# The causal mask for the row maxima: from matmuls to VectorE's reduction

### What does this kernel compute?

```python
q, k, v = x @ Wq, (x @ Wc) @ Wk, (x @ Wc) @ Wv        # split into 16 heads
scores = einsum('bhqd,bhkd->bhqk', q, k) / 4
scores = where(causal, scores, lowest)                # key after query: masked
attn = softmax(scores)
x = layernorm(x + (attn @ v) @ Wo + bo)
# each token goes to the one expert with the highest sigmoid(x @ router_w)
x = layernorm(x + prob * ((silu(x @ gate[e]) * (x @ up[e])) @ down[e]))
```

### What was edited?

The mask tile `causal` becomes 512 columns wide, zero but for its last 128 columns, which hold the old mask. The mask matmul goes. VectorE's reduction becomes one operation that adds the last w columns of `causal` to a score tile of w columns, writes the sum back into the tile in PSUM and takes the maximum. Units S0 and S1, which were reduced by one operation for two heads, take two. A `nop` stands behind the wait.

```diff
-        causal = sb("causal", [P, P], BF16)
+        causal = sb("causal", [P, T], BF16)
...
                             w = (qt + 1) * P
-                            nc.tensor.matmul(dst[:, 0:w], q_stack[0:KS, hh_, qt * P:w], k_stack[0:KS, hh_, 0:w],
-                                             start=True, stop=False)
-                            return nc.tensor.matmul(dst[:, qt * P:w], ident_b[:], causal[:], start=False, stop=True)
+                            return nc.tensor.matmul(dst[:, 0:w], q_stack[0:KS, hh_, qt * P:w], k_stack[0:KS, hh_, 0:w],
+                                                    start=True, stop=True)
...
                         dve.wait_ge(unit_ready, ready)
+                        apart(dve)
+
+                        def row_maxima(h, qt, at):
+
+                            w = (qt + 1) * P
+                            return V.tensor_tensor_reduce(pa[:, s, at:at + w], pa[:, s, at:at + w], causal[:, T - w:T],
+                                                          1.0, MASKED, ALU.add, ALU.max, row_max[:, h, qt:qt + 1])
+
                         if u < 2:
-                            V.tensor_reduce(row_max[:, 2 * u:2 * u + 2, 1], pa[:, s, :].rearrange("p (h t) -> p h t", h=2),
-                                            AX.X, ALU.max).then_inc(unit_read[s], 1)
+                            for j in range(2):
+                                last = row_maxima(2 * u + j, 1, j * 2 * P)
                         elif u < 6:
-                            V.tensor_reduce(row_max[:, u - 2, 2:3], pa[:, s, 0:3 * P], AX.X, ALU.max)
-                            V.tensor_reduce(row_max[:, u - 2, 0:1], pa[:, s, 3 * P:T], AX.X, ALU.max)\
-                                .then_inc(unit_read[s], 1)
+                            row_maxima(u - 2, 2, 0)
+                            last = row_maxima(u - 2, 0, 3 * P)
                         else:
-                            V.tensor_reduce(row_max[:, u - 6, 3:4], pa[:, s, :], AX.X, ALU.max).then_inc(unit_read[s], 1)
+                            last = row_maxima(u - 6, 3, 0)
+                        last.then_inc(unit_read[s], 1)
```

More of the change, by code:

```diff
@@ L1166, in _ @@
                                  base=0, channel_multiplier=1)
-            g_.affine_select(out=causal[:], in_=causal[:], pattern=[[-1, P]], compare_op=ALU.is_ge, fill=MASKED,
+            g_.affine_select(out=causal[:, T - P:T], in_=causal[:, T - P:T], pattern=[[-1, P]], compare_op=ALU.is_ge, fill=MASKED,
                              base=0, channel_multiplier=1)
```

### What did one profiled run look like?

The page is one execution under the profiler, slowest core; times in us unless marked ns, Lnnn a source line. Parts: engine busy times, 40 slices in busy tenths (PEclk is TensorE's granted clock), DMA queues, the critical chain, the costliest instruction groups (busy, mean ns, idle before and its releaser), DMA issues.

```text
span 423.2 us, 8382 instructions
## 1 busy us (share of the span) xinstructions
PE 358.1 (85%) x2290; PEld 220.5 (52%) x2291; DVE 265.7 (63%) x705; ACT 169.6 (40%) x329; POOL 147.9 (35%) x197
## 2 busy tenths in 40 slices
PE   0546998699986999887999987999889999999991
PEld 0434564345644665554656532566446666656661
DVE  8556969377796787796797974267633443434442
ACT  2111456357563457553555665524122222222120
POOL 8130154022642136731164235213522322333324
PEclk9968799799999799998999998999999999999998
DMA  4158437824565544468156444702411011110100
GB/s 150 66 193 253 137 105 232 247 59 139 184 200 175 164 132 170 164 209 234 42 174 176 152 151 153 238 23 84 143 52 32 29 37 49 47 46 27 39 8 0
DMA packets 38028, 52.00 MB, mean 123 GB/s; under 512 B 5101, under 2 KB 28784, under 8 KB 38000
## 3 DMA queue, kind: packets, MB, share of 16 engines
q1 hardware_dynamic: 35712, 47.04, 36.1%
q0 software_dynamic: 1872, 4.22, 2.8%
q10 hardware_dynamic: 416, 0.39, 0.3%
HBM read 33.46 MB, written 18.90 MB: 124 GB/s over the span
## 4 chain that ended last, share of the span: by engine, by line
PE 65%; SPq 11%; DVE 7%; DMA 5%; issue 5%; ACT 3%; POOL 3%; POOLq 0%; ACTq 0%; DVEq 0%
PE pa L546 18%; SPq L422 9%; PE pb L546 8%; PE pa L635 8%; PE pv L696 7%; PE pb L663 7%; PE pa L527 6%; DMA down<-qk_stacks 4%; PE pa L637 3%; PE pb L557 2%; PE pa L703 2%; ACT probs L845 2%; DVE region L1131 2%; PE pa L727 1%; PE pv L540 1%
## 5 line engine op out<-in xcount | busy, mean ns | idle before, releaser
L845 ACT ACTIVATE probs<-pb 128x512 f32<-128x512 f32 x160 | 89.9, 596 | 75.2 <-PE pb L663 74.7
L1178 POOL TENSOR_SCALAR_AFFINE_SELECT probs<-probs 128x512 f32<-128x512 f32 x64 | 40.0, 641 | 117.2 <-ACT probs L845 117.1
L635 PE MATMUL pa<-down 96*128 96x256 bf16 (+3 forms) x256 | 69.1, 328 | 10.2 <-DMA down<-qk_stacks 9.4
L663 PE MATMUL pb<-down 99*128 99x512 bf16 (+3 forms) x256 | 60.4, 313 | 7.9 <-DMA down<-maxT 4.4
L637 PE MATMUL pa<-causal,ident_b 128*128 128x128 bf16 x256 | 52.5, 236 | 0.0
L1192 POOL DMA_INDIRECT out_dram<-probs,zi x23 | 25.1, 1090 | 69.1 <-DVE probs L935 67.5
L696 PE MATMUL pv<-probs,vv 128*32 128x256 f32 (+3 forms) x512 | 44.9, 447 | 4.4 <-POOL probs L1178 4.3
L546 PE MATMUL pa<-gate,probs 128*128 x92 | 43.6, 597 | 2.4 <-ACT probs L801 1.8
L910 DVE TENSOR_TENSOR probs<-pa,probs 128x512 f32<-128x512 f32 x23 | 15.9, 690 | 47.2 <-PE pa L546 42.0
L635 PEld LDWEIGHTS pa<-down 96*128 96x128 bf16 x256 | 27.2, 106 | 34.7 <-issue 18.2
L546 PE MATMUL pb<-down,probs 128*128 x184 | 43.8, 381 | 1.5 <-ACT probs L807 1.5
(11 more groups left out here) (149 smaller groups left out, 515.2 us busy)
## 6 DMA issues: line engine op xcount, KB each, us to landing
qk_stacks<-part SPq DMA_DIRECT2D x96, 128.0 KB, 2.1
down<-qk_stacks SPq DMA_DIRECT2D x32, 384.0 KB, 4.6
gate<-L_ffn_gate_w_dram SPq DMA_DIRECT2D x8, 512.0 KB
up<-L_ffn_up_w_dram SPq DMA_DIRECT2D x8, 512.0 KB
down<-L_ffn_down_w_dram SPq DMA_DIRECT2D x8, 512.0 KB, 4.9
xs<-expert_rows SPq DMA_DIRECT2D x23, 129.0 KB, 2.0
x_in<-x_turned_dram SPq DMA_DIRECT2D x4, 512.0 KB, 5.6
xr<-L_attn_x_dram SPq DMA_DIRECT2D x4, 512.0 KB, 4.4
```

The lines of the kernel that those rows point to most:

```text
L635: nc.tensor.matmul(dst[:, 0:w], q_stack[0:KS, hh_, qt * P:w], k_stack[0:KS, hh_, 0:w], start=True, stop=False)
L663: return nc.tensor.matmul(pb[:, u % 2, col:col + w], k_stack[0:KM, hh_, kt * P:(kt + 1) * P], q_stack[0:KM, hh_, kt * P:T], start=True, st ...
L845: nc.scalar.activation(probs[:, u, :], pb[:, u % 2, :], ACT.Exp, scale=SCORE_SCALE)\
L1178: return g_.affine_select(out=view, in_=view, pattern=[[0, k] for k in blocks] + [[1, P]], compare_op=ALU.is_ge, fill=0.0, base=0, channel ...
```

### What were the times without the change?

| | before |
|---|---|
| time, median of 3 | 425.44 us (421.97 to 425.72) |
| the profiled execution: time, span | 424.92 us, 423.2 us |
| TensorE matmul busy | 358.1 us (85%) |
| VectorE busy | 265.7 us (63%) |
| ScalarE busy | 169.6 us (40%) |
| granted TensorE clock, mean | 0.952 of full speed |
| chain that ended last: TensorE, SyncE's sequencer, VectorE | 65%, 11%, 7% |
| chain that ended last: L635, L663, L637 (mask matmul) | 8%, 7%, 3% |

### What was expected?

TensorE was taken as the busier engine in the score stages, VectorE close behind. 425.4 us less 13 us gained on TensorE plus 10 us charged for VectorE made about 422 us, range 412 to 441 us.

### Faster or slower?

New time over old: 1.0101, so slower.

| | before | after |
|---|---|---|
| time, median of 4 | 425.58 us (421.97 to 425.83) | 428.74 us (428.39 to 428.88) |
| ratio | | 1.0101, 95% interval 1.0063 to 1.0138 |
| profiled execution: time, span | 424.92, 423.2 us | 428.39, 426.6 us |
| TensorE, VectorE busy | 358.1, 265.7 us | 353.3, 279.7 us |
| chain: TensorE, SyncE's sequencer, VectorE, issue | 65%, 11%, 7%, 5% | 49%, 14%, 11%, 10% |

What follows compares the result with a forecast made beforehand.

Steps and rivals of the forecast that it cites:

- 13 us gained on TensorE: Score tiles for the row maxima: removing 256 mask matmuls gains 12.7 us, their 3% of the span on the chain of waits.
- 10 us lost to VectorE: Score tiles: about 10 of VectorE's 22 us of added work reach the path, since bursts hold banks TensorE wants.
- An element-wise operation over a bank: VectorE, 512 elements of pa: 690 ns against 681 for the reduction; 256 operations at 9 ns more cost 2 us.
- 60 ns: VectorE's row maxima: estimated cost of the running maximum beside each element-wise result, so 15 us in all.
- The 22 us: VectorE's added work: 5 us for splitting 32 reductions, 2 us for 256 element-wise operations, 15 us for the running maximum.
- The way to a slower kernel: Score stages: a second small operation each time, VectorE gets about 47 us more and bounds; slower by over 1% had 0.34.
- The price of one matmul: TensorE at full clock: the next matmul starts 0.05 to 0.06 us after a mask matmul, about 15 us in all.
- VectorE's 46 us of idle time: VectorE between 55 and 255 us: idle time into which the 22 us of added work was said to fit.

### Why was the prediction wrong: the gain was counted as if no other engine stood close behind?

The prediction was 422 us, 13 us gained on TensorE less 10 us lost to VectorE. Measured was 428.74 us against 425.58, slower by 1.0% (by the ratio over all executions; so are the percentages below, with the medians beside them).

**The main cause.** VectorE's new operation costs more time than the removal of the mask matmuls gives. The operation alone, with the matmuls left in, made the kernel 1.76% slower (431.86 against 424.56 us, about 7.5 us). The removal alone, with the plain reductions, made it 0.64% faster (422.52 against 424.56 us, about 2.7 us), and 0.98% faster where the removal spared the prologue (419.85 against 425.14 us, about 4.2 us). With the whole change in the bodies only, the loss was 1.06% (428.98 against 425.14 us), against 1.01% with the change everywhere, so the bodies alone suffice to make it.

**What was right.** An element-wise operation over a bank takes the time of a reduction and a little more, and the running maximum was taken to add a small cost to each: 60 ns were put down, and by the pace of back-to-back units the whole new operation costs 0.05 us more (0.76 us against 0.67 us for a unit of two). The trace has a second instruction that reads the accumulator, 256 times, each of 0.14 us and beside the next operation. The Trainium skill says on the page "VectorE: DVE Perf Modes", section "Two Vector instructions with no wait between them", that an operation that also writes out its accumulator is two instructions. The trace agrees, with 256 of each.

The charge of 10 us to the path for VectorE was near the 7.5 us measured, but partly by luck: its work grew by 14.0 us and not by 22, and a larger part of it, about half, reached the path. The 22 us took the length of records for their price (157 ns fixed for each operation), while back to back the reductions of 384 and 128 columns, of 0.55 and 0.28 us, start 0.47 and 0.20 us apart. The way to a slower kernel that the prediction named, a whole small operation of 157 ns each time and about 442 us, did not come about: the second instruction is there but runs beside the next operation. The prediction does not work out the 442 us, which lie outside its own range.

**What failed.** The step that counted 12.7 us, the mask matmuls' 3% of the chain of waits, as "the gain if nothing else comes to bound", and put 13 us of it into the sum. With the removal alone it measured 2.7 to 4.2 us. The price of one matmul, 0.06 us at full clock, was right where TensorE was the bound: two score tiles of 512 columns took 0.55 us with their masks and 0.43 us without. But a share of the chain says what was waited for last, not how far behind the next engine is. Without the matmuls TensorE reaches a bank, an exponential or a masked tile sooner and waits there: in the trace of the kernel that lacks them in the bodies and reduces as before, its weight loads wait 3.3 us more for ScalarE, 4.6 us more for GpSimd and some 4 us more for VectorE between 55 and 250 us. (That execution was the fastest of seven; in the kernel without any mask matmul the three grow by 1.9, 1.3 and 3.2 us.) VectorE's row maxima, absent before from the chain of waits between 136 and 163 us, had 17% of the like stretch there, with no dearer operation yet. So the change loads an engine that the removal alone already brings forward. VectorE's 46 us of idle time between 55 and 255 us were a sum over stretches with and without score units; with the whole change the score matmuls waited 10.5 us for their banks, against 0.7 us. That these waits took the missing gain is read from the traces; no run took them away one by one, so the share of each stays open.

**The clock** took a part that is not settled. With 36 matmuls instead of 74 between 33 and 49 us, TensorE stayed at 1.2 GHz until about 57 us in the trace of after, against 48 us before, and the clock fell once more as the experts began, where the first gate matmuls took 3.77 us instead of 1.98. Filler matmuls ahead of the experts took that fall out of the trace, and with it 2.6 us of the stretch from the last row maxima to the end, but the median only went to 427.44 us (ratio 1.0083) with an interval that overlaps that of after. Filler matmuls in the prologue restored the clock there and gained nothing that could be told from noise (428.36 us, ratio 1.0059). In the removal alone the mean clock fell from 0.950 to 0.935, so a part of its missing gain may be the clock's. With the removal in the bodies only, the clock was level (0.949 against 0.948), and the gain was still only about 4.2 us. The loss does not need the clock: with the whole change in the bodies only the kernel lost 1.06% at 0.947 against 0.948.

### What carries over to other kernels?

Take a share of the chain of waits as a bound on a removal's gain and not as the gain: here 12.7 us of chain gave 2.7 to 4.2 us, and the traces point to the next engines in the stretch. Look for the idle time of those engines within the bursts, not over the stage. Moving work from the busiest engine to one that is busy for about 80% of a stage pays only if the price there is below what the removal gives: here 7.5 us against 2.7 us. The kernel with the lowest time of those run (419.85 us) took the matmuls out of the bodies and moved nothing to VectorE; it leaves the mask out of the maxima there, so a maximum can be that of a masked key.

### What did the runs show of the hardware?

VectorE's fused add and maximum is two records, and the accumulator read (0.14 us) starts together with the next operation. The operations follow each other 0.25 us apart for 128 columns and 0.52 us for 384, against 0.20 and 0.47 us for the plain reductions. So the sum of busy times by group (117.4 + 36.4 us) overstates the engine's time.

One mask matmul of 128 columns cost 0.06 us of TensorE's sequence at full clock and 0.11 us at the lower one. The Trainium skill's page "TensorE: Matmul & The Clock Gate", section "What you observe", gives gaps of 56 and 107 ns for such matmuls back to back, and the trace agrees.

Two kernels with the same code up to the last transpose of the maxima reached it at 246.9 us in one execution and at 251.7 us in another, with a mean granted clock over the execution of 0.938 and 0.921: differences of one per cent in this kernel need several executions of each.
